# Four rotated heads and twelve through DRAM in a relative-position attention and expert block

## The chip, the cores and the metric

The kernel runs on one Trainium2 chip, as one program on all 8 NeuronCores; each core takes one batch element, and the cores exchange nothing. The metric is the device time in microseconds of the slowest core. A core has five engines with a queue of instructions each: TensorE (PE, with its weight loads shown as PEld), VectorE (DVE), ScalarE (ACT), GpSimd (POOL) and SyncE (SP). SP only issues DMAs here. Work on one engine runs in the order in which it is written; between engines it is ordered by semaphores.

## The reference

For one core x is 512 x 128 (S = 512, D = 128). The input is normalised; the output is x plus a relative-position attention with 16 heads of 8 columns plus a mixture of 8 experts (two chosen for each row).

```python
AC = einsum('bihd,bjhd->bhij', q + u, k)
BD = einsum('bihd,jhd->bhij', q + v, p)      # p = sinusoids @ Wpos
BD = _relative_shift(BD)                     # pad one column, reshape, drop the first row
attn = softmax((AC + BD) / sqrt(d))
out = (attn @ val) @ Wf + bf
...
for e in range(E):                           # cw: weights of the best two experts
    x1, x3 = split(xf @ W13[e])
    out = out + cw[:, e:e+1] * ((silu(x1) * x3) @ W2[e])
```

What matters is the shift of BD. Each head needs its 512 x 512 position scores with row i moved by an amount that depends on i.

## The kernel before, in words

The 16 heads are cut into 64 **units** (`UNITS`), one for each head and each block of 128 query rows (T = 4 blocks). A head gets its shifted position scores in one of two ways.

- **Rotated** heads (`h < NT`, here NT = 8). The shift is put into the query instead of the scores: `angles` (L614, matmuls at L623) projects the query, `turn_products` (L864) multiplies it by cosines and sines on VectorE (L871, L872), `turn_sum` (L364) and `turn_low` (L369) on GpSimd and `turn_high` (L485) on ScalarE split the turned query into two float16 parts. `diagonals` (L626, 24 matmuls at L632 and L635) computes the blocks on the diagonal, which `place_diagonals` (L874, L880 and L883) puts into the tile `placed`; `turned_scores` (L652, 18 matmuls for a head at L661) adds the rest straight into the bank of the content scores.
- Heads **through DRAM** (ND = 16 - NT, here 8). `position_scores` (L594, one matmul for a unit at L602) makes the unshifted scores, `evac_scores` (L478) copies them on ScalarE to the tile `bdw`, `write_scores` (L259) writes the head to DRAM with rows of 513 and `read_scores` (L266) reads it back with rows of 512 into `bdr`, which is the shift. `bdw` and `bdr` have three slots each (WRING, RING): a copy into a slot waits for the write of the head three before, a read for the transposes of the head three before.

A unit then goes through a chain over three engines: content matmul on PE (`content_scores`, L647), add and row maximum on DVE (`add_scores`, L949), exponential on ACT (`softmax_exp`, L494), four 128x128 transposes on PE (`transposes`, L676), copy to float16 on ACT (`evac_high`, L499) and the remainder on DVE (`evac_low`, L956), eight narrow matmuls with the values on PE (`weighted_v`, L689). The experts run between: 24 hidden jobs (`hidden`, L708, with tanh on ACT at L505 and two DVE steps at L987 and L995, splits on GpSimd) and 16 half down-projections (`down`, L720).

All of it is one loop over 66 **steps**, written out by hand on every engine: at step k PE makes the content scores of unit k + 1, the transposes of unit k - 2 and the values of unit k - 4. Tables set the rest: `order_of_heads` (L57) takes two rotated and two DRAM heads in turn in each of four groups; `evac_at` (L81) says at which step which position scores are copied out; `ANGLES_AT` (L68) places the angles of rotated heads 1 to 7 (the diagonals follow three steps later); `JOB_AT`, `DOWN_AT` (L70, L71) place the expert work; `Q_AT`, `K_AT`, `P_AT` (L62) place the projections of later head groups, each a float32 matmul of 512 columns into the one bank `y_ps` (L585, L588, L592), from which ACT (`hold_high`) and DVE (`make_slot`) make the operands. A projection is worth four heads. Before the loop, the operands of head groups 0 and 2 are made and head 0 is rotated.

Angles and diagonals use the same two PSUM banks as the hidden jobs, so `banks_free` (L607) makes them wait for the DVE steps of the last job, and the next job waits until the diagonals are placed.

SP issues everything that is moved, from one queue (L273 to L312): inputs, then in turn a write of scores (which waits for four ACT copies), its read (which waits for the write to land) and the loads of experts 3 to 7 (each of which waits until GpSimd has split the expert three before).

Of the kernel before, what the change touches and what calls it, by code (L numbers as in the profile page):

```python
# [5 lines left out]
ALU = mybir.AluOpType  # L6
# [7 lines left out]
P = 128  # L14
# [7 lines left out]
def build(nc, x, W13, W2, wproj, colsd, rowsd, wf, wpos_t, table, masks, order, trig, encoded, out):  # L22
# [6 lines left out]
    T = S // P  # L29
    HD = 8  # L30
# [13 lines left out]

    NT = 2 * GH
    TG = NT // GH
# [30 lines left out]
    LAST = UNITS + 1  # L77
    W13_AT = {2: 1, 9: 2, 18: 3, 22: 4, 29: 5, 35: 6, 43: 7}
    W2_AT = {5: 0, 13: 1, 20: 2, 26: 3, 32: 4, 38: 5, 45: 6, 53: 7}

    evac_at = {0: 2, 1: 3}  # L81
    for d, first in enumerate((2, 6, 12, 20, 27, 34, 42), start=1):
        for t in range(T):
            evac_at[first + t] = T * d + t

    with ExitStack() as ctx:
# [90 lines left out]
        x1T_ps, x2T_ps, lg_ps, v_ps = bd_ps, y_ps, y_ps, pv_ps  # L177
        p_ps = {2: y_ps, 3: y_ps}
        q_ps = (tp_ps[0], y_ps, tp_ps[1], y_ps)
        k_ps = (pv_ps, y_ps, y_ps, y_ps)  # L180
# [49 lines left out]
        def slots_made(kind, n):  # L230
            return ORDER[kind[0]].index(n) + 1

# [16 lines left out]
        def _(sp):  # L249
# [8 lines left out]

            def write_scores(d):  # L259
                sp.wait_ge(s["bd_out"], T * (d + 1))  # L260
                if d == 0:
                    sp.wait_ge(s["pad_set"], 1)
                sp.dma_start(scratch[d].rearrange("(p w) -> p w", p=P),
                             bdw[:, d % WRING, :, :].rearrange("p t s -> p (t s)")).then_inc(s_written[d % WRING], 16)
# [33 lines left out]
            write_scores(4)  # L298
            read_scores(4)
            load_expert(6)  # L300
            write_scores(5)
            read_scores(5)
            load_expert(7)
            write_scores(6)
            read_scores(6)
            write_scores(7)
            read_scores(7)

# [6 lines left out]
        def _(pool):  # L315
# [76 lines left out]
            def norm_heads(n, last=False):  # L392
                units = GU // 2 if last else GU
                ge(pool, "out_copied", n + 1)
                pool.tensor_tensor(tmp[:, 0:units, :], ob[:, 0:units, 0:HD], ob[:, 0:units, HD:2 * HD],
                                   ALU.add).then_inc(s["out_summed"], 1)
                ge(pool, "out_summed", n + 1)
                ge(pool, "sums_inv", n + 1)
                for i, dst in enumerate((heads0,) if last else (heads0, heads)):
                    u = slice(i * 2 * T, (i + 1) * 2 * T)  # L400
                    pool.tensor_tensor(dst[:, :, 2 * n:2 * n + 2, :].rearrange("p t g d -> p g t d"),
                                       tmp[:, u, :].rearrange("p (g t) d -> p g t d", t=T),
                                       rs[:, u].rearrange("p (g t) -> p g t", t=T).unsqueeze(3).broadcast_to([P, 2, T, HD]),
                                       ALU.mult).then_inc(s["heads_made"], 1)

# [39 lines left out]
        def _(act):  # L445
# [32 lines left out]
            def evac_scores(b):  # L478
# [54 lines left out]
            hold_high(0, "qu")  # L533
            hold_high(2, "qv")
            hold_high(2, "p")
            turn_high(0)
            hold_high(2, "qu")
            act.wait_ge(s["v_mm"], 1)
# [5 lines left out]
            for step in range(0, LAST + 1):  # L544
# [38 lines left out]
        def _(pe):  # L583
# [155 lines left out]
            pe.wait_ge(s["x2Tq_made"], 1)  # L739
            project_q(2)  # L740
            pe.wait_ge(s["wp4_made"], 1)
            project_p(2)
            angles(0)
# [14 lines left out]
            for step in range(0, LAST + 1):  # L758
                for k in due(step, LT, UNITS):
                    if k == 0:  # L760
                        pe.wait_ge(s["slot_qu"], 1)
                    if k == 1:
                        pe.wait_ge(s["slot_qu"], slots_made("qu", 2))
                    transposes(k)
# [25 lines left out]
                if step in Q_AT:  # L790
                    if Q_AT[step] == 3:
                        pe.wait_ge(s["slot_k"], slots_made("k", 2))
                    else:
                        pe.wait_ge(s["y_scaled"], 2)
                    project_q(Q_AT[step])
                if step in K_AT:
                    if K_AT[step] == 2:
                        pe.wait_ge(s["lg_copied"], 1)
                    elif K_AT[step] == 1:
                        pe.wait_ge(s["slot_qu"], slots_made("qu", 1))  # L800
                    else:
                        pe.wait_ge(s["y_scaled"], 4)
                    project_k(K_AT[step])
                if step in P_AT:
                    pe.wait_ge(s["slot_qu"], slots_made("qu", 3))
                    project_p(P_AT[step])
                if step == HEADS0_AT:
                    pe.wait_ge(s["heads_made"], 2 * NG - 1)
                    pe.wait_ge(s["y_scaled"], 2 * E)
                    for t in range(T):  # L810
                        mm = pe.transpose(y_ps[0:D - HW, t * P:(t + 1) * P],
                                          heads0[:, t, :, :].rearrange("p g d -> p (g d)"), idf)
                    mm.then_inc(s["heads0_turn"], 1)
                for kind, what in pieces.get(step, []):
                    if kind == "down":
                        if what == (0, 0):
                            pe.wait_ge(s["slot_p"], slots_made("p", 3))
                        elif what == (1, 0):
                            pe.wait_ge(s["slot_k"], slots_made("k", 1))
                        elif what == (2, 0):  # L820
                            pe.wait_ge(s["slot_k"], slots_made("k", 3))
# [18 lines left out]
        def _(dve):  # L840
# [127 lines left out]
            def norm_last_heads():  # L968
# [49 lines left out]
            V.tensor_tensor(turned_q[:, 0, 1, 0:S], turn_a, turned_q[:, 0, 0, 0:S], ALU.subtract).then_inc(s["angle_lo"], 1)  # L1018
            make_slot(2, "p")
            make_slot(2, "qv")  # L1020
            make_slot(2, "qu")
            dve.wait_ge(s["x_hi"], 1)
# [147 lines left out]
```

## Time and profile before

| | us |
|---|---|
| three runs, slowest core | 221.35, 221.4, 222.24 (median 221.4) |
| profiled execution, span of its slowest core (core 3) | 220.2 |
| spans of the eight cores | 210.9 to 220.2 |
| busy in core 3's span: PE, DVE, ACT, POOL | 183.8, 156.3, 140.1, 125.4 |
| DMA of core 3 | 24.03 MB |

The profile gives the span of a core from its first to its last instruction; the runs' median is 1.2 us longer than the span of the slowest core. All rows below are of that core unless they name another one. Times in windows, chains and timelines are counted from the start of the span. A chain of waits is followed back from the last instruction, at each step to what released it.

### The profile page before, as it was taken

The page shows a single profiled execution, that of the slowest core. Times are in us where ns is not written, and L with a number is a line of the kernel's source. Part 1 is how long each engine was busy: PE and PEld are TensorE (multiplying, and loading weights), DVE is VectorE, ACT ScalarE, POOL GpSimd, SP SyncE. Part 2 cuts the span into 40 slices and gives each one's busy share as a digit, 9 for nine tenths or more (in the row PEclk, how much of TensorE's full clock was granted, in tenths as well). Part 3 has the DMA queues.
Part 4 walks back from the last instruction along what each step waited for, and adds up shares of the span by engine and source line. Part 5 has one row for each costly group of instructions (what it writes and reads, how often), then busy time and mean ns, then how long its engine had stood idle before and what let it go on. Part 6 is the DMA issues. An engine that isn't in the chain of part 4 may idle for free.

```text
span 220.2 us, 4945 instructions; the slowest of 8 cores (210.9 to 220.2 us)
## 1 busy us (share of the span) xinstructions
PE 183.8 (84%) x1716; PEld 124.0 (56%) x1716; DVE 156.3 (71%) x338; ACT 140.1 (64%) x264; POOL 125.4 (57%) x165
## 2 busy tenths in 40 slices
PE   0296999883869995999899988989979999998864
PEld 0142446452248754667547647657567676766653
DVE  0627966886894866687697695876877978779752
ACT  2566444585372886268858776686777875678852
POOL 8373038434253557059798498596985983365210
PEclk9999559998585996799969999999999999999997
DMA  6983016392387543500444345304500450000001
GB/s 134 261 213 124 0 72 124 89 289 42 156 160 130 191 152 139 191 1 3 120 170 191 100 191 193 96 1 194 191 3 0 195 192 3 0 4 0 3 0 48
DMA packets 8175, 24.03 MB, mean 109 GB/s; under 512 B 1176, under 2 KB 4184, under 8 KB 6104
## 3 DMA queue, kind: packets, MB, share of 16 engines
q1 hardware_dynamic: 7864, 23.45, 34.7%
q8 instruction: 14, 0.23, 0.5%
q10 hardware_dynamic: 288, 0.28, 0.5%
q14 instruction: 9, 0.07, 0.2%
HBM read 15.06 MB, written 8.67 MB: 108 GB/s over the span
## 4 chain that ended last, share of the span: by engine, by line
PE 56%; DVE 16%; issue 10%; ACT 8%; POOL 6%; DMA 3%; DVEq 0%; ACTq 0%; POOLq 0%
PE bank L708 11%; PE bank L676 7%; PE bank L661 7%; PE bank L647 6%; PE bank L720 6%; PE bank L632 3%; DVE PTl L956 3%; PE bank L635 3%; PE bank L689 3%; DVE hb L987 3%; DMA acc<-x 3%; ACT hb L505 2%; PE bank L592 2%; PE bank L588 2%; DVE bdr L949 2%
## 5 line engine op out<-in xcount | busy, mean ns | idle before, releaser
L494 ACT ACTIVATE bdr<-bdr,nmax 128x512 f32<-128x512 f32 x64 | 46.2, 723 | 23.3 <-DVE nmax L949 23.0
L956 DVE TENSOR_TENSOR PTl<-bank,PTh 128x512 f16<-128x512 f32 x64 | 43.5, 682 | 3.6 <-ACT PTh L499 3.5
L676 PE MATMUL bank<-tab,bdr 128*128 128x128 f32 x256 | 40.1, 281 | 3.2 <-DVE PTl L956 2.7
L499 ACT ACTIVATE PTh<-bank 128x512 f16<-128x512 f32 x64 | 37.5, 589 | 8.1 <-PE bank L676 7.9
L708 PE MATMUL bank<-xnT,w 128*128 128x512 f16 (+1 forms) x144 | 38.7, 409 | 1.5 <-DVE placed L883 1.2
L676 PEld LDWEIGHTS bank<-tab,bdr 128*128 128x128 f32 x256 | 29.8, 145 | 15.2 <-issue 10.1
L647 PE MATMUL bank<-slot_k,slot_qu 32*128 32x512 f16 x64 | 25.9, 405 | 12.1 <-DVE nmax L949 10.3
L386 POOL TENSOR_SCALAR hh<-hb 128x512 f16<-128x512 f32 (+1 forms) x24 | 14.8, 618 | 29.8 <-DVE hb L995 29.0
L389 POOL TENSOR_TENSOR hl<-hb,hh 128x512 f16<-128x512 f32 (+1 forms) x24 | 27.8, 1158 | 2.0
L949 DVE CUSTOM_DVE_ANT_0 bdr<-bank,placed 128x512 f32<-128x512 f32 x32 | 22.0, 688 | 8.3 <-PE bank L661 8.0
L987 DVE SCALAR_TENSOR_TENSOR hb<-hb,bank 128x512 f32<-128x512 f32 (+1 forms) x24 | 16.5, 685 | 14.4 <-ACT hb L505 14.4
L505 ACT ACTIVATE hb<-bank 128x512 f32<-128x512 f32 (+1 forms) x24 | 14.3, 597 | 19.0 <-PE bank L708 18.5
L708 PEld LDWEIGHTS bank<-xnT,w 128*128 128x128 f16 (+1 forms) x144 | 14.8, 110 | 19.8 <-issue 10.4
L949 DVE CUSTOM_DVE_ANT_0 bdr<-bank,bdr 128x512 f32<-128x512 f32 x32 | 21.9, 684 | 3.9 <-PE bank L647 3.5
L661 PE MATMUL bank<-enc,turned_q 128*128 128x383 f16 (+5 forms) x144 | 22.7, 289 | 0.4 <-DVE turned_q L1018 0.4
L689 PE MATMUL bank<-vv,PTh 128*128 128x17 f16 x256 | 20.8, 171 | 1.2 <-DVE PTl L956 1.1
L483 ACT ACTIVATE bdw<-bank 128x512 f32<-128x512 f32 x32 | 19.1, 599 | 2.9 <-PE bank L602 2.9
L689 PE MATMUL bank<-vv,PTl 128*128 128x17 f16 x256 | 20.5, 170 | 0.0
L689 PEld LDWEIGHTS bank<-vv,PTh 128*128 128x128 f16 x256 | 18.7, 96 | 1.6 <-issue 1.0
L720 PE MATMUL bank<-w,hh 128*128 128x128 f16 (+1 forms) x192 | 18.8, 225 | 0.0
L720 PE MATMUL bank<-w,hl 128*128 128x128 f16 (+1 forms) x96 | 17.8, 224 | 0.0
L367 POOL TENSOR_TENSOR xn<-xn 128x512 f32<-128x512 f32 x7 | 8.9, 1269 | 15.0 <-DVE xn L872 15.0
(131 smaller groups left out, 338.4 us busy)
## 6 DMA issues: line engine op xcount, KB each, us to landing
scratch<-bdw SPq DMA_DIRECT2D x8, 1026.0 KB, 6.6
bdr<-scratch SPq DMA_DIRECT2D x8, 1024.0 KB, 4.9
wstage<-W SPq DMA_DIRECT2D x8, 344.0 KB
w2stage<-W SPq DMA_DIRECT2D x8, 128.0 KB
trig_sb<-trig SPq DMA_DIRECT2D x1, 640.0 KB, 9.3
enc<-encoded SPq DMA_DIRECT2D x1, 513.0 KB, 10.2
w2stage<-W SPq DMA_DIRECT2D x8, 44.0 KB
tab<-table SPq DMA_DIRECT2D x1, 320.0 KB, 6.9
```

Of the source, the lines that this page charges most:

```text
L389: pool.tensor_tensor(hl[0:w, e % 2, f, :], hb[0:w, j % HB, :], hh[0:w, e % 2, f, :], ALU.subtract).then_inc(s["hidden_lo"], 1)
L494: act.activation(e, e, ACT.Exp, bias=nmax[:, k % GU:k % GU + 1], scale=-1.0).then_inc(s["exp_done"], 1)
L499: act.activation(PTh[:, k % PTR, :], turned_bank(k)[:, :], ACT.Copy).then_inc(s["hi_made"], 1)
L647: mm = pe.matmul(ac_ps[:, :], slot["qu"][r, n, t * P:(t + 1) * P], slot["k"][r, n, :], start=True, stop=not turned(k))
L661: mm = pe.matmul(dst, q, e, start=False, stop=(m == len(below + above) - 1))
L676: mm = pe.transpose(turned_bank(k)[:, c * P:(c + 1) * P], scores_of(k)[:, c * P:(c + 1) * P], idf)
L689: mm = pe.matmul(pv_ps[:, i * VC:(i + 1) * VC], pt[:, k % PTR, c * P:(c + 1) * P], vv[:, c, h, 0:VC], start=(m == 0), stop=(m == len(parts ...
L708: mm = pe.matmul(dst[0:w, :], w13[:, wp, e % WR, o + P * f:o + P * f + w], xnT[:, xp, :], start=(m == 0), stop=(m == len(TERMS) - 1))
L720: mm = pe.matmul(y, (hl if hp else hh)[0:w, e % 2, f, t * P:(t + 1) * P], w2[0:w, wp, e % WR, f, :], start=(m == 0), stop=(m == len(parts) ...
L949: V.tensor_tensor_reduce(out=scores_of(k), in0=ac_ps[:, :], in1=moved, scale=-SCALE, scalar=3.0e38, op0=ALU.add, op1=ALU.min, accum_out=nm ...
L956: V.tensor_tensor(PTl[:, k % PTR, :], turned_bank(k)[:, :], PTh[:, k % PTR, :], ALU.subtract).then_inc(s["lo_made"], 1)
L987: V.scalar_tensor_tensor(out=h, in0=h, scalar=1.0, in1=x1_ps[0:w, :], op0=ALU.add, op1=ALU.mult).then_inc(s["gate_done"], 1)
```

## The change

The number of rotated heads goes from 8 to 4 (NT = GH), so twelve heads go through DRAM. The four groups of the order hold 2, 1, 1 and 0 rotated heads and 2, 3, 3 and 4 DRAM heads. Every table is written anew. `write_scores` moves from SP's queue into ScalarE's, behind the exponential of the step that copies a head's last block out; SP keeps reads and loads. Head group 1 takes the place of group 2 before the loop. In the last group the heads that GpSimd and DVE normalise are all DRAM heads, so DVE waits once more for GpSimd there.

```diff
-    NT = 2 * GH
+    NT = GH
...
-    order_of_heads = [h for n in range(NG) for h in (2 * n, 2 * n + 1, NT + 2 * n, NT + 2 * n + 1)]
+    T_OF, D_OF = ((0, 2), (2, 3), (3, 4), (4, 4)), ((0, 2), (2, 5), (5, 8), (8, 12))
+    order_of_heads = [h for t, d in zip(T_OF, D_OF) for h in (*range(*t), *range(NT + d[0], NT + d[1]))]
...
-    ORDER = {"p": (2, 3), "q": (0, 2, 3, 1), "k": (0, 2, 1, 3)}
-    Q_AT, K_AT, P_AT = {6: 3, 14: 1}, {4: 2, 16: 1, 22: 3}, {8: 3}
+    ORDER = {"p": (1, 2, 3), "q": (0, 1, 2, 3), "k": (0, 1, 2, 3)}
+    Q_AT, K_AT, P_AT = {12: 2, 33: 3}, {4: 1, 21: 2, 42: 3}, {14: 2, 35: 3}
...
-    ANGLES_AT = {-1: 1, 7: 2, 13: 3, 23: 4, 29: 5, 39: 6, 45: 7}
+    ANGLES_AT = {-1: 1, 7: 2, 23: 3}
...
-    JOB_AT = (0, 3, 5, 8, 11, 14, 17, 19, 21, 22, 24, 27, 28, 30, 33, 35, 37, 38, 40, 43, 46, 49, 52, 55)
-    DOWN_AT = (10, 12, 18, 20, 25, 27, 31, 34, 37, 40, 42, 44, 50, 52, 59, 61)
+    JOB_AT = (0, 3, 5, 8, 11, 13, 15, 18, 20, 22, 24, 27, 29, 32, 34, 37, 39, 41, 44, 46, 48, 51, 53, 55)
+    DOWN_AT = (9, 11, 17, 19, 23, 25, 30, 31, 38, 40, 45, 47, 52, 54, 58, 60)
...
-    for d, first in enumerate((2, 6, 12, 20, 27, 34, 42), start=1):
+    for d, first in enumerate((2, 9, 13, 18, 25, 30, 34, 38, 42, 46, 50), start=1):
...
-            write_scores(0)
             read_scores(0)
-            write_scores(1)
+            load_expert(3)
             read_scores(1)
-            write_scores(2)
-            load_expert(3)
+            load_expert(4)
             read_scores(2)
-            load_expert(4)
-            write_scores(3)
             read_scores(3)
             load_expert(5)
...
+            def write_scores(d):
+                act.wait_ge(s["bd_out"], T * (d + 1))
+                if d == 0:
+                    act.wait_ge(s["pad_set"], 1)
+                act.dma_start(scratch[d].rearrange("(p w) -> p w", p=P),
+                              bdw[:, d % WRING, :, :].rearrange("p t s -> p (t s)")).then_inc(s_written[d % WRING], 16)
...
                 if step < UNITS:
                     softmax_exp(step)
+                if evac_at.get(step, 0) % T == T - 1:
+                    write_scores(evac_at[step] // T)
...
                 if step in Q_AT:
-                    if Q_AT[step] == 3:
-                        pe.wait_ge(s["slot_k"], slots_made("k", 2))
-                    else:
-                        pe.wait_ge(s["y_scaled"], 2)
+                    pe.wait_ge(s["y_scaled"], 2 if Q_AT[step] == 2 else 8)
                     project_q(Q_AT[step])
...
                 ge(dve, "out_copied", NG + 1)
+                ge(dve, "heads_made", 2 * NG - 1)
```

The remaining lines of the diff renumber waits and slices to fit: the heads of a group are normalised by their counts, and the constants of the rotation are packed for one head group instead of two, which halves the input `wpos_t`.

## Rows read from the trace of the kernel before

**Rows 1.** Windows of core 3: stretch, length, busy us by engine, PEclk, DMA share, GB/s.

```profile
core 3: us, PE busy (x) PEld busy (x) DVE busy (x) ACT busy (x) POOL busy (x), PEclk, DMA share, GB/s
27.00:91.00 64.00, 53.41 (x412) 33.77 (x412) 45.61 (x98) 36.91 (x69) 29.39 (x34) 0.79 0.52 140
53.80:60.60 6.80, 4.70 (x10) 1.67 (x11) 5.73 (x16) 2.30 (x5) 1.26 (x1) 0.50 0.44 154
91.00:209.00 118.00, 109.26 (x1179) 77.34 (x1177) 92.13 (x195) 85.66 (x165) 82.48 (x108) 0.98 0.26 91
195.00:205.00 10.00, 8.72 (x101) 6.16 (x99) 8.53 (x21) 8.40 (x15) 4.96 (x8) 1.00 0.01 2
```

**Rows 2.** The chain of waits, whole span: shares of the span by engine.

```profile
PE 56%; DVE 16%; issue 10%; ACT 8%; POOL 6%; DMA 3%; DVEq 0%; ACTq 0%; POOLq 0%
```

**Rows 3.** Spans and granted TensorE clock of core 3 and its die.

```profile
core 3: 220.2 us, clock 0.915
...
die 0 (median of its cores): 214.1 us, clock 0.946
```

**Rows 4.** Timelines of ACT and PE: start, us, instruction, idle before it.

```profile
100.38 0.60 ACT L499 ACTIVATE PTh<-bank 128x512 f16<-128x512 f32 x1
100.85 0.61 ACT L483 ACTIVATE bdw<-bank 128x512 f32<-128x512 f32 x1
...
55.90 0.60 PE L647 MATMUL bank<-slot_k,slot_qu 32*128 32x512 f16 x1 [3.10 <-DVE nmax L949]
```

**Rows 5.** Pieces of the chain of waits, in time: start, us, what.

```profile
56.51 2.01 PE bank L585 x2
...
86.57 0.32 PE bank L632 x3
...
89.13 1.81 PE bank L592 x2
...
106.35 0.86 PE bank L592 x2
...
132.79 1.23 POOL xn L367
...
134.76 1.10 POOL turned_q L371
...
138.46 0.00 PE bank L602
...
172.50 0.22 PE bank L623 x2
...
178.12 0.60 PE bank L661 x6
178.72 0.17 PE bank L632 x3
...
179.90 0.17 PE bank L635 x3
```

**Rows 6.** Groups by line and form: count, busy us, mean ns, idle before.

```profile
L483 ACT ACTIVATE bdw<-bank 128x512 f32<-128x512 f32 x32 | 19.1, 599 | 2.9 <-PE bank L602 2.9
...
L871 DVE TENSOR_TENSOR xn<-bank,trig_sb 128x512 f32<-128x512 f32 x8 | 5.5, 688 | 1.3 <-PE bank L623 1.3
...
L883 DVE COPY_PREDICATED placed<-trig_sb,bank 128x512 f32<-128x512 int32 x8 | 6.0, 747 | 0.3
```

**Rows 7.** The 64 exponentials (one a step): ns min/median/max, first and last start.

```profile
L494 ACT ACTIVATE bdr<-bdr,nmax x64: 709/722/758, 26.8 to 209.1; 128x512 f32<-128x512 f32 x64
```

**Rows 8.** Writes and reads of scores on SP: ns to issue, us from issue to landing.

```profile
L263 SPq DMA_DIRECT2D scratch<-bdw x8: 319/331/333, 31.3 to 171.2; - x8
...
DMA to landing us min/median/max: 4.6/6.6/10.8
...
L270 SPq DMA_DIRECT2D bdr<-scratch x8: 319/326/332, 39.6 to 175.9; - x8
...
DMA to landing us min/median/max: 4.7/4.9/7.2
```

More of the change, by code:

```diff
@@ L177, in build @@
         x1T_ps, x2T_ps, lg_ps, v_ps = bd_ps, y_ps, y_ps, pv_ps
-        p_ps = {2: y_ps, 3: y_ps}
-        q_ps = (tp_ps[0], y_ps, tp_ps[1], y_ps)
+        p_ps = {1: y_ps, 2: y_ps, 3: y_ps}
+        q_ps = (tp_ps[0], tp_ps[1], y_ps, y_ps)
         k_ps = (pv_ps, y_ps, y_ps, y_ps)
@@ L257, in load_expert @@
                 sp.dma_start(w2stage[0:FW[-1], e % WST, FT - 1, :], W2[e, (FT - 1) * P:F, :]).then_inc(s_w[e], 16)
[L259 to L264, printed above, removed]
             def read_scores(d):
@@ L285, in _ @@
             sp.dma_start(wf_sb[:, :], wf).then_inc(s["wf_in"], 16)
-            write_scores(0)
             read_scores(0)
-            write_scores(1)
+            load_expert(3)
             read_scores(1)
-            write_scores(2)
-            load_expert(3)
+            load_expert(4)
             read_scores(2)
-            load_expert(4)
-            write_scores(3)
             read_scores(3)
             load_expert(5)
-            write_scores(4)
             read_scores(4)
             load_expert(6)
-            write_scores(5)
             read_scores(5)
             load_expert(7)
-            write_scores(6)
             read_scores(6)
-            write_scores(7)
-            read_scores(7)
+            for d in range(7, ND):
+                read_scores(d)
             sp.wait_ge(s["heads_added"], 1)
@@ L398, in norm_heads @@
                 ge(pool, "sums_inv", n + 1)
[L399 to L404, printed above, removed]
+                spans = ((heads0, T_OF[n], 0), (heads, D_OF[n], T_OF[n][1] - T_OF[n][0]))
+                if last:
+                    spans = ((heads, (ND - 4, ND - 2), 0),)
+                for dst, (a, b), at in spans:
+                    if b > a:
+                        u = slice(at * T, (at + b - a) * T)
+                        pool.tensor_tensor(dst[:, :, a:b, :].rearrange("p t g d -> p g t d"),
+                                           tmp[:, u, :].rearrange("p (g t) d -> p g t d", t=T),
+                                           rs[:, u].rearrange("p (g t) -> p g t", t=T).unsqueeze(3).broadcast_to(
+                                               [P, b - a, T, HD]),
+                                           ALU.mult).then_inc(s["heads_made"], 1)
             def add_biases():
@@ L533, in _ @@
             hold_high(0, "qu")
-            hold_high(2, "qv")
-            hold_high(2, "p")
+            hold_high(1, "qv")
+            hold_high(1, "p")
             turn_high(0)
-            hold_high(2, "qu")
+            hold_high(1, "qu")
             act.wait_ge(s["v_mm"], 1)
@@ L739, in _ @@
             pe.wait_ge(s["x2Tq_made"], 1)
-            project_q(2)
+            project_q(1)
             pe.wait_ge(s["wp4_made"], 1)
-            project_p(2)
+            project_p(1)
             angles(0)
@@ L762, in _ @@
                     if k == 1:
-                        pe.wait_ge(s["slot_qu"], slots_made("qu", 2))
+                        pe.wait_ge(s["slot_qu"], slots_made("qu", 1))
                     transposes(k)
@@ L790, in _ @@
                 if step in Q_AT:
-                    if Q_AT[step] == 3:
-                        pe.wait_ge(s["slot_k"], slots_made("k", 2))
-                    else:
-                        pe.wait_ge(s["y_scaled"], 2)
+                    pe.wait_ge(s["y_scaled"], 2 if Q_AT[step] == 2 else 8)
                     project_q(Q_AT[step])
                 if step in K_AT:
-                    if K_AT[step] == 2:
+                    if K_AT[step] == 1:
                         pe.wait_ge(s["lg_copied"], 1)
-                    elif K_AT[step] == 1:
-                        pe.wait_ge(s["slot_qu"], slots_made("qu", 1))
                     else:
-                        pe.wait_ge(s["y_scaled"], 4)
+                        pe.wait_ge(s["y_scaled"], 4 if K_AT[step] == 2 else 10)
                     project_k(K_AT[step])
                 if step in P_AT:
-                    pe.wait_ge(s["slot_qu"], slots_made("qu", 3))
+                    pe.wait_ge(s["slot_qu"], slots_made("qu", P_AT[step]))
                     project_p(P_AT[step])
                 if step == HEADS0_AT:
-                    pe.wait_ge(s["heads_made"], 2 * NG - 1)
+                    pe.wait_ge(s["heads_made"], 2 * (NG - 1))
                     pe.wait_ge(s["y_scaled"], 2 * E)
@@ L815, in _ @@
                     if kind == "down":
[L816 to L821, printed above, removed]
+                        if what in ((0, 0), (2, 0), (5, 0)):
+                            pe.wait_ge(s["slot_k"], slots_made("k", {0: 1, 2: 2, 5: 3}[what[0]]))
+                        elif what in ((1, 0), (4, 0)):
+                            pe.wait_ge(s["slot_p"], slots_made("p", {1: 2, 4: 3}[what[0]]))
                         down(*what)
@@ L1018, in _ @@
             V.tensor_tensor(turned_q[:, 0, 1, 0:S], turn_a, turned_q[:, 0, 0, 0:S], ALU.subtract).then_inc(s["angle_lo"], 1)
-            make_slot(2, "p")
-            make_slot(2, "qv")
-            make_slot(2, "qu")
+            make_slot(1, "p")
+            make_slot(1, "qv")
+            make_slot(1, "qu")
             dve.wait_ge(s["x_hi"], 1)
@@ L1138, in column @@
         return np.asarray(a).reshape(D, 1)
-    NT = 2 * GH
+    NT = GH
     columns = []
```

4 lines of the change are left out of this document (2 added, 2 removed).

## The prediction

> **What bounds the kernel now.** I read the windows first. Of core 3's 220.2 us the loop takes two stretches. In the first, 27 to 91 us, the granted clock is 0.79 and PE is busy 53.4 of 64 us. In the second, 91 to 209 us, the clock is 0.98 and PE is busy 109.3 of 118 us, with VectorE at 92.1 and ScalarE at 85.7 [rows 1]. So PE is nearly solid in the second stretch, but the others are not idle: 78% and 73%. The chain of waits agrees: 56% of it is PE and 16% VectorE; DMA is 3%, which is mostly the first load [rows 2]. The metric is the slowest core; core 3 is 6 us longer than its die's median at a lower clock [rows 3]. Where it loses the clock shows in two rows: PE stood 3.10 us waiting for VectorE's maximum before 55.90 us [rows 4], and the stretch 53.8 to 60.6 us was granted 0.50, which is 1.2 GHz [rows 1].
>
> The sum is made against the 220.2 us of this execution; the median of the runs, 221.4 us, is 1.2 us above it, and I take the difference off the median.
>
> **What leaves PE.** The rotated heads that go are those with angles at steps 13, 29, 39 and 45. A rotated step costs 0.60 us of the chain beyond the content matmul; 16 such steps (20 to 23, 36 to 39, 48 to 55) are 9.6 us, all in the second stretch. The diagonals of one head are eight pieces of 0.17 us, from 178.72 to 180.07 us, so 1.35 us at full clock; the head of step 13 has its own at half clock, from 86.57 to 89.13 us, 2.56 us. That is 3 x 1.35 = 4.1 in the second stretch and 2.56 in the first. Angles are 0.22 us a head where they run beside other work: 0.7 and 0.2 us [rows 5].
>
> **What leaves the others.** GpSimd loses a sum and a split for each head. At 132.79 and 134.76 us they are on the chain, with 1.23 and 1.10 us, and PE's diagonals wait for them [rows 5]. They count between 0 and 4 x 2.33 = 9.3 us; I take the one head seen, 2.3 us, in the second stretch. VectorE loses two products of 0.69 us and two placings, of which the select is 0.75 us [rows 6]; with the other placing at the product's price that is 2.8 us a head, 11.3 in all. I cost it at nothing, as PE covers it: PE is 17 us busier than VectorE in the second stretch. If that cover is gone it is a gain.
>
> **Projections.** Five stood in the first stretch and one in the second; now three and four. One K leaves a half-clock place (1.81 us), one Q leaves the first stretch (at the full price of the same float32 form, 0.86 us), and P moves from 2.01 us at half clock to 0.86 if step 14 runs at full clock: 1.81 + 0.86 + 1.15 = 3.8 us out of the first stretch, 3 x 0.86 = 2.6 us into the second [rows 5]. Q at step 12 now waits for a scaling that ScalarE does late in that same step; behind it on PE stand the next job and P. PE may stand there for up to the 3.10 us seen before 55.90 us [rows 4], or not at all. I count it at zero, since that older stall, at Q and P of steps 6 and 8, goes away in exchange.
>
> **What is added.** Sixteen position matmuls: between 0 and the 0.60 us of a rotated step. At 138.46 us one ends with the content matmul beside it, which reads other partitions, and adds 0.00 us [rows 5]; nearly all new ones have such a partner, so I take 0. Sixteen copies on ScalarE at 0.60 us each [rows 6], 0.47 us from start to start when one follows another (100.38 to 100.85 us) [rows 4]. Twelve DMA issues on ScalarE at 0.33 us, SP's price [rows 8]: 0 if the exponential of 0.72 us [rows 7] still runs meanwhile, 4.0 us if not. Each waits only for copies that stand ahead of that exponential on its own engine, so it adds no wait; behind it in the queue are the operand copies, the float16 copy and the scalings. SP, rid of eight writes, waits for landings as before. VectorE's new wait near the end is for GpSimd work of a half group some four steps older; 0.
>
> So PE's path gets shorter by 2.56 + 0.2 + 3.8 = 6.6 us in the first stretch and by 9.6 + 4.1 + 0.7 + 2.3 - 2.6 = 14.1 us in the second; 20.7 in all.
>
> **What is late next.** ScalarE. In the second stretch it had 85.7 us. Add 16 x 0.47 for copies, 4 x 0.60 for operand copies of three more projections, 8 x 0.33 for issues; take off 3 x 0.60 for the turned queries: 96.4 us. The densest 10 us before, 195 to 205 us, kept it 84% busy, with VectorE at 85% [rows 1]. At 84% the stretch would need 115 us, a gain of 3; if it could be busy throughout, all 14.1 us would come. I take 110.5 us (87%), a gain of 7.5, a little below the middle of the two: the 84% is what three busy engines allowed each other, and PE now has more room. In the first stretch VectorE is busy 5.73 of 6.8 us even where the clock is half [rows 1], so I take three quarters of 6.6, 5.0 us. 221.4 - 12.5 = 208.9, say **209 us**.
>
> **The clock, weighed.** By the rows PE keeps full clock where it is busy 87% (195 to 205 us, 1.00) [rows 1], and my 110.5 us keep it at about that: (109.3 - 14.1 + 2.3) / 110.5 = 88%. So the sum holds no loss. The Trainium skill, TensorE: Matmul & The Clock Gate, section "HAM oscillation — how this bites in real kernels", says that a PE left waiting between bursts falls back to half rate and runs the next burst cold. That speaks against this change, which takes dense PE work away and leaves the waits; with it the sum would be the fourth rival's. The row at 55.90 us and the 0.50 behind it agree with the rule; that the rest of the loop will meet it, no row shows.
>
> **Rivals.**
> 1. All of PE's relief is collected: ScalarE and VectorE keep up as they do in bare steps. 221.4 - 20.7 = 200.7 us. For: PE is 93% busy in the second stretch. Against: three engines would all stand near 90%. Chance 0.13.
> 2. ScalarE becomes the bound at the 84% seen: 3 us from the second stretch and half of 6.6 from the first, 215 us. For: copies, issues and operand copies all land on it. Chance 0.17.
> 3. Scores land late, and the time is longer than before. A DRAM head's last copy is at step f + 3 and its first add at f + 10, seven steps. Steps took (209.1 - 26.8) / 63 = 2.9 us [rows 7], and would take 2.7: 18.9 us. Write and read took 6.6 + 4.9 at the median, 10.8 + 7.2 = 18.0 us at worst [rows 8], one in flight at a time. Now a head's read shares the engines with the next head's write and a load. From 18.9 us on, each of the eight heads from d = 4 makes VectorE wait; at 21 us it is 2.1 x 8 = 17 us, 226 us. The Trainium skill, DMA: Bandwidth & Descriptors, section "Issuing engines are not separate DMA queues", says that DMAs of several issuing engines run on the same DMA engines and interleave, so that the second queue saves only issue time. No row here has two such queues in flight. Against the rival: the median pair has 7 us to spare, and DMA was 26% busy in the second stretch [rows 1]. Chance 0.13.
> 4. The clock falls more often on the slowest core. A stretch like 53.8 to 60.6 us does in 6.8 us what full clock does in half, so costs up to 3.4; four more give 209 + 4 x 3.1 = 221.4 us, no change. Against: fewer projections in the first stretch. Chance 0.07.
>
> **The numbers.** My forecast has 0.50. A measurement of this kernel tells about 0.5% from no change. Faster: forecast, rivals 1 and 2, 0.80; same: rival 4, 0.07; slower: rival 3, 0.13. The range must leave out no more than 0.20, which is rivals 3 and 4; it reaches from rival 1's 201 to 218, beyond rival 2's 215 by the 3.1 us of one clock stretch.
>
> **What would show it.** Right: second stretch some 7 us shorter with ScalarE near 87% and ScalarE's or VectorE's waits in the chain in place of the rotation's lines; ScalarE's write issues at 0.33 us; no idle time of VectorE put down to reads; the half-clock stretch at steps 7 and 8 gone. Wrong: VectorE's add waits for reads (rival 3); ScalarE's share at 84% or its issues near 1 us (rival 2); more granted 0.50 after 91 us (rival 4); or diagonals and rotated steps whose place is taken by waits of the same length.

## The result and the profile after

The change made the kernel slower: 236.3 us at the median of five executions (232.7 to 243.0) against 221.4 us, a ratio of 1.0575 with a 95% interval of 1.045 to 1.070. The predicted 209.0 us and the range of 201 to 218 us are both missed, on the other side of the kernel before. (In some executions of every kernel here the cores of one die run at a lower clock and take some per cent longer; ratios leave those out, medians and the spans of values below hold them.) The profiled execution took 232.7 us, and its slowest core is core 5.

The windows of core 5, with columns as in [rows 1]: the two stretches, then two in which the engines stand still and two behind them.

```profile
27.00:91.00 64.00, 56.42 (x514) 35.74 (x512) 49.58 (x110) 43.73 (x84) 34.50 (x42) 0.90 0.55 137
91.00:205.00 114.00, 86.07 (x808) 57.29 (x808) 69.26 (x146) 76.11 (x147) 63.39 (x87) 0.86 0.71 169
...
140.00:156.00 16.00, 4.23 (x46) 2.76 (x44) 2.13 (x7) 3.75 (x9) 3.09 (x3) 0.68 0.58 118
156.00:162.00 6.00, 6.00 (x53) 4.66 (x52) 4.17 (x9) 4.46 (x10) 4.14 (x7) 0.71 0.57 235
...
184.00:206.00 22.00, 14.11 (x133) 9.71 (x131) 10.83 (x23) 11.12 (x23) 8.68 (x14) 0.81 0.79 198
206.00:214.00 8.00, 6.89 (x62) 5.21 (x63) 4.44 (x12) 4.68 (x9) 3.26 (x6) 0.71 0.00 1
```

The second stretch was PE-bound before [rows 1]. Now no engine is near full in it: PE has 86 of 114 us, ScalarE 76, VectorE 69. What grew is the DMA share, 0.26 to 0.71, at 169 GB/s. From 140 to 156 us even PE has 4 of 16 us, and right behind each standstill the granted clock is 0.71, a mix of 2.4 and 1.2 GHz.

The waits of core 5 (us in total, times, longest) and the chain by engine:

```profile
ACT bdr L493 <- DVE nmax L943: 43.4, 31, 11.9
...
PE bank L648 <- DVE nmax L943: 27.3, 14, 11.8
...
DVE bdr L943 <- issue: 22.1, 2, 13.8
```

```profile
PE 39%; issue 19%; DVE 18%; ACT 11%; DMA 8%; POOL 2%; DVEq 0%; ACTq 0%
```

PE's share of the chain is down from 56% [rows 2] to 39%. ScalarE and PE wait for VectorE's sum L943, and the sum itself stands twice for 22.1 us in all. "Issue" means that the profile names no releaser; the timeline of VectorE shows which sums these are, and the transfers say what they waited for.

```profile
154.53 0.69 DVE L943 CUSTOM_DVE_ANT_0 bdr<-bank,bdr 128x512 f32<-128x512 f32 x1 [13.77 <-issue]
...
202.67 0.69 DVE L943 CUSTOM_DVE_ANT_0 bdr<-bank,bdr 128x512 f32<-128x512 f32 x1 [8.30 <-issue]
```

These are the first sums of DRAM heads 6 and 10 (steps 40 and 56). Single writes (L481) and reads (L264) of core 5, cut out by windows, each with its us from issue to landing: write 6 is issued at 123.4 us and takes 13.0; its read (first below) follows at once, while the write of head 7 (second) is in flight; the last two are the write and the read of head 10:

```profile
L264 SPq DMA_DIRECT2D bdr<-scratch x1: 335/335/335, 136.5 to 136.5; - x1
DMA to landing us min/median/max: 17.9/17.9/17.9
...
L481 ACTq DMA_DIRECT2D scratch<-bdw x1: 327/327/327, 135.0 to 135.0; - x1
DMA to landing us min/median/max: 17.7/17.7/17.7
...
L481 ACTq DMA_DIRECT2D scratch<-bdw x1: 326/326/326, 179.5 to 179.5; - x1
DMA to landing us min/median/max: 15.1/15.1/15.1
...
L264 SPq DMA_DIRECT2D bdr<-scratch x1: 320/320/320, 194.6 to 194.6; - x1
...
DMA to landing us min/median/max: 7.9/7.9/7.9
```

136.5 + 17.9 = 154.4 us: the sum starts at 154.53. For head 10, 179.5 + 15.1 = 194.6, and 194.6 + 7.9 = 202.5: the sum starts at 202.67. So both standstills are late scores, the third rival. A head's pair took 30.9 and 23.0 us. Over all twelve heads the groups that answer to [rows 7, 8] read:

```profile
L493 ACT ACTIVATE bdr<-bdr,nmax x64: 713/722/755, 26.8 to 219.8; 128x512 f32<-128x512 f32 x64
...
L481 ACTq DMA_DIRECT2D scratch<-bdw x12: 326/326/333, 31.4 to 188.8; - x12
...
DMA to landing us min/median/max: 7.2/10.5/17.7
...
L264 SPq DMA_DIRECT2D bdr<-scratch x12: 319/328/336, 39.0 to 200.4; - x12
...
DMA to landing us min/median/max: 4.8/6.6/17.9
```

An issue on ScalarE is 0.33 us, as predicted. The write's median is 10.5 us where [rows 8] had 6.6, and both worst cases are near 18 us where they had 10.8 and 7.2.

### The profile page after: what moved, and what is told of

Same layout as the page of the kernel before. It is cut to its first block, busy times and chain, and to the rows that moved or that the text cites. A ratio compares the mean times of both kernels' runs of the same rounds, so it can differ in the third digit from the quotient of the medians.

```text
span 230.9 us, 4607 instructions; the slowest of 8 cores (219.7 to 230.9 us)
## 1 busy us (share of the span) xinstructions
PE 177.3 (77%) x1558; PEld 117.0 (51%) x1558; DVE 146.8 (64%) x323; ACT 146.1 (63%) x277; POOL 115.0 (50%) x157
## 4 chain that ended last, share of the span: by engine, by line
PE 39%; issue 19%; DVE 18%; ACT 11%; DMA 8%; POOL 2%; DVEq 0%; ACTq 0%
PE bank L709 8%; PE bank L677 7%; DMA scratch<-bdw 6%; PE bank L721 5%; PE bank L648 5%; DVE PTl L950 4%; DVE bdr L943 4%; DVE hb L982 3%; PE bank L662 3%; ACT hb L504 2%; DMA acc<-x 2%; PE bank L690 2%; ACT bdr L493 2%; PE bank L589 2%; ACT PTh L498 2%
## 5 line engine op out<-in xcount | busy, mean ns | idle before, releaser
L943 DVE CUSTOM_DVE_ANT_0 bdr<-bank,bdr 128x512 f32<-128x512 f32 x48 | 32.8, 684 | 32.7 <-issue 22.1
L677 PE MATMUL bank<-tab,bdr 128*128 128x128 f32 x256 | 44.2, 301 | 4.0 <-DVE PTl L950 3.6
L709 PE MATMUL bank<-xnT,w 128*128 128x512 f16 (+1 forms) x144 | 42.1, 437 | 1.6 <-DVE placed L877 0.8
L677 PEld LDWEIGHTS bank<-tab,bdr 128*128 128x128 f32 x256 | 33.3, 158 | 18.3 <-issue 9.0
L475 ACT ACTIVATE bdw<-bank 128x512 f32<-128x512 f32 x48 | 28.6, 598 | 4.0 <-PE bank L603 4.0
L982 DVE SCALAR_TENSOR_TENSOR hb<-hb,bank 128x512 f32<-128x512 f32 (+1 forms) x24 | 16.4, 685 | 12.7 <-ACT hb L504 12.7
L648 PEld LDWEIGHTS bank<-slot_k,slot_qu 32*128 32x128 f16 x64 | 5.9, 92 | 34.6 <-DVE nmax L943 26.7
L721 PE MATMUL bank<-w,hh 128*128 128x128 f16 (+1 forms) x192 | 20.6, 237 | 0.6 <-ACT ysb L467 0.6
L603 PE MATMUL bank<-slot_p,slot_qv 32*128 32x512 f16 x48 | 20.5, 431 | 0.5 <-ACT bdw L475 0.4
L721 PE MATMUL bank<-w,hl 128*128 128x128 f16 (+1 forms) x96 | 19.6, 237 | 0.0
L367 POOL TENSOR_TENSOR hb<-hb,x3c 88x512 f32<-88x512 f32 x8 | 10.1, 1266 | 18.4 <-ACT x3c L510 18.4
## 6 DMA issues: line engine op xcount, KB each, us to landing
scratch<-bdw ACTq DMA_DIRECT2D x12, 1026.0 KB, 10.5
enc<-encoded SPq DMA_DIRECT2D x1, 513.0 KB, 10.3
```

The lines of the kernel that those rows point to most:

```text
L648: mm = pe.matmul(ac_ps[:, :], slot["qu"][r, n, t * P:(t + 1) * P], slot["k"][r, n, :], start=True, stop=not turned(k))
L677: mm = pe.transpose(turned_bank(k)[:, c * P:(c + 1) * P], scores_of(k)[:, c * P:(c + 1) * P], idf)
L709: mm = pe.matmul(dst[0:w, :], w13[:, wp, e % WR, o + P * f:o + P * f + w], xnT[:, xp, :], start=(m == 0), stop=(m == len(TERMS) - 1))
L721: mm = pe.matmul(y, (hl if hp else hh)[0:w, e % 2, f, t * P:(t + 1) * P], w2[0:w, wp, e % WR, f, :], start=(m == 0), stop=(m == len(parts) ...
L943: V.tensor_tensor_reduce(out=scores_of(k), in0=ac_ps[:, :], in1=moved, scale=-SCALE, scalar=3.0e38, op0=ALU.add, op1=ALU.min, accum_out=nm ...
L982: V.scalar_tensor_tensor(out=h, in0=h, scalar=1.0, in1=x1_ps[0:w, :], op0=ALU.add, op1=ALU.mult).then_inc(s["gate_done"], 1)
```

## The experiments

Theories: the scores are late because a head's chain of copy, write and read is too long for its seven steps (L) or because the bytes take too long at any lead (R); the second queue is to blame (Q); the compute side or the clock is (C); a read beside a write is (M).

**Is the sum for the engines right?** The changed kernel with little or half of the score traffic: from the fourth DRAM head on only 128 columns, or 1024 in the second kernel, are written, and as many read. The rest is left out.

```diff
...
-                act.dma_start(scratch[d].rearrange("(p w) -> p w", p=P),
-                              bdw[:, d % WRING, :, :].rearrange("p t s -> p (t s)")).then_inc(s_written[d % WRING], 16)
+                n = T * (S + 1) if d < RING else 128
+                act.dma_start(scratch[d].rearrange("(p w) -> p w", p=P)[:, 0:n],
+                              bdw[:, d % WRING, :, :].rearrange("p t s -> p (t s)")[:, 0:n]).then_inc(s_written[d % WRING], 16)
```

> The change with short transfers: from the fourth DRAM head on only 128 of 2052 columns of a partition are written and read back, so most position scores of nine heads are left out and what stands in their place is old data. Every instruction, wait and issue stays. L and Q: the loss goes; 203 to 213 us, near the 209 us of the prediction if its sum over the engines was right, no wait of VectorE for reads, granted clock after 91 us above 0.95. C: 225 us or more, as ScalarE's issues and the clock are untouched.

> The change with half of each transfer from the fourth DRAM head on: 1024 of 2052 columns of a partition written and read back unshifted, so half the shifted scores of nine heads are left out. Theory R (rate: a core gets some 170 GB/s when all eight move scores, and the bytes decide): the loss goes nearly all, 208 to 214 us, writes near 6 us. Theory M (mixing: a write and a read in flight together slow each other, whatever their size): part of the loss stays, 214 to 224 us, and a write that meets a read still takes 8 us or more.

Measured: 208.1 us (207.8 to 208.3) with 128 of 2052 columns, 209.9 us (208.9 to 212.6) with half. No wait of VectorE for a read is left in the first. Its exponentials, and its window from the middle of step 17, which is where 91 us lay before, to its last exponential:

```profile
L498 ACT ACTIVATE bdr<-bdr,nmax x64: 714/722/753, 25.9 to 195.0; 128x512 f32<-128x512 f32 x64
```

```profile
79.80:195.00 115.20, 103.39 (x1035) 71.27 (x1033) 84.53 (x182) 91.81 (x180) 74.03 (x101) 0.94 0.17 28
```

Without late scores the changed kernel is the predicted 209 us within 1 us (by two misses that cancel, as told below); a step is (195.0 - 25.9) / 63 = 2.7 us. The clock in that window, 0.94, stays under the 0.95 that was expected. C falls as the cause of the loss. Half the bytes are enough to lose the lateness.

**Chain or bytes?** All bytes are moved, but a read fetches the scores of three heads earlier (so the sum gets another head's scores), and thus never waits for a write that is still in flight. The change itself was run again, on another chip than this kernel.

```diff
-                ge(sp, s_written[d % WRING], 16 * (d // WRING + 1))
+                src = d if d < RING else d - RING
+                ge(sp, s_written[src % WRING], 16 * (src // WRING + 1))
...
```

> The change with full traffic but without the chain from write to read: from the fourth DRAM head on the read fetches the scores written three heads earlier, which have long landed, so it starts as soon as its slot is free (the scores of nine heads are those of another head; SP waits for all writes at the end). L as a chain of two latencies: 209 to 218 us, the waits of VectorE nearly gone. L as a rate (the 2 MB of a head and the loads don't fit the time of four steps): 225 us or more, writes still 10 us or more. Q: 225 us or more. C: 225 us or more.

> The change itself once more, beside the three others and the kernel before on one chip. All theories: 230 to 240 us here. Against it stands the kernel with the writes back on SP's queue, 226.8 us on its chip: if two queues cost by themselves (Q2), this one is 6 us or more above that; if the two chips differed, it comes out near 227 us.

Measured: 218.9 us (217.7 to 220.2) with the older scores; the change again 230.5 us, ratio 1.061 (1.047 to 1.076). So the chain is worth some 11.6 us of the 22.4 between 230.5 and 208.1 (the two were on different chips), and the mere traffic the other 10.8: with the read no longer behind its write, both take longer still (medians 14.6 and 16.0 us), and VectorE still waits 12.4 us for reads that land just before the sum. Neither L nor R holds alone.

**The queue.** Writes back on SP's queue, each ahead of its read; the same with each write held until the read ahead of it has landed (the wait on the read below is in that kernel alone); and the kernel before with its writes on ScalarE's queue, twice.

```diff
+            def write_scores(d):
+                sp.wait_ge(s["bd_out"], T * (d + 1))
+                if d:
+                    sp.wait_ge(s_read[(d - 1) % RING], 16 * ((d - 1) // RING + 1))
...
+            write_scores(7)
             read_scores(7)
```

> The change with only its queue undone: the twelve writes of scores go back to SP's queue, each ahead of its own read. Theory L (late scores: twelve heads with seven steps between last copy and first add are too close together for the write, the read and the loads that now overlap, whatever the queue): still slower than before, 228 to 242 us, VectorE's add still stands for reads by more than 10 us. Theory Q (two queues: reads and writes interleaved from two queues slow each other; in one queue they follow each other): 207 to 214 us, writes back near 5 us and reads near 5 us. Theory C (compute: ScalarE's longer queue and the lower clock, not the transfers): 228 to 242 us with hardly any wait for reads.

> The writes on SP's queue as in the first experiment, and each write also waits until the read of the head before has landed, so that a write and a read of scores are never in flight together; all bytes move, the output is the reference's. M: each takes about 5 us again, a head's pair 10 to 10.5 us instead of 11.6, and the time falls below the 226.8 us of the first experiment, to 216 to 222 us. R: the pair still needs 11.5 us or more, as the added landing times are not hidden, and the time is 226 to 234 us.

> The kernel before with only the queue changed: its eight writes issued by ScalarE behind the exponential, reads and loads left on SP in their order. L: 219 to 223 us, no difference, since its heads have up to fourteen steps from last copy to first add and transfers rarely meet. Q: 224 to 230 us, as overlapping transfers of two queues land late here too. C: 221 to 224 us.

> The kernel before, with eight rotated heads, its writes of scores issued by ScalarE (a run of it gave 218.3 beside 220.8 us), now with an interval that can tell 1 per cent. Theory Q (the queue of its own is worth something by itself, since a read no longer stands behind a write in SP's order): 0.985 to 0.995 of the kernel before. Theory N (nothing: no read of the kernel before was late): 0.995 to 1.005.

Measured: 226.8 us (224.0 to 227.4) on one queue, still slower than before; 230.3 us (226.2 to 232.0) one at a time. The waits of the one-queue run:

```profile
DVE bdr L956 <- issue: 11.7, 5, 3.3
...
DVE bdr L956 <- DMA bdr<-scratch: 7.4, 3, 3.6
```

The lateness is there with one queue, spread over eight short waits in place of two long ones and one of 1.5 us. So the second queue is not what makes scores late. Between 226.8 us and the 230.5 and 236.3 us of the change lie 4 and 10 us, but the runs were not all on one chip, and the second run of the change came out neither near 227 us nor 6 us or more above it: what the queue is worth in the change stays open. M falls as the main cause: with the read kept off the write, the write's medians on the eight cores are 6.9 to 9.3 us where one queue had 9.2 to 11.4, but not the 5 us that M expects, and the time is no shorter. The kernel before with ScalarE's queue gave 218.3 beside 220.8 us at the median of one run, and a ratio of 1.010 (1.002 to 1.018) in the other, slower than either theory had it: no gain from the queue is shown there, and a loss of up to 1.8% is not excluded.

**Which of the two transfers?** Full writes with small reads (the first line below, in the read), and the reverse (the second, in the write). Left out, from the fourth DRAM head on: 1920 of 2048 columns of the reads, or 1924 of 2052 of the writes (the full reads then fetch one of the first three heads).

```diff
+                n = 128 if d >= RING else T * S
...
+                n = T * (S + 1) if d < RING else 128
```

> The change with full writes and short reads (64 KB instead of 1024 KB from the fourth DRAM head on; most position scores of nine heads are left out), about the bytes of the half transfers, but in one direction. M: writes land in 5 to 6 us and the time is 208 to 211 us, at or below that of the half transfers. R: as the half transfers within 1.5 us, writes 6 to 8 us. If writes to DRAM are slow by themselves: writes stay at 9 us or more and the time at 215 us or more.

> From the fourth DRAM head on 128 of 2052 columns are written, and the read has its full size but takes the scores of one of the first three heads; it still waits for the small write of its own head. The counterpart of the run with full writes and small reads (213.1 us). Theory R (the bytes of the pair decide): reads of 5 to 6 us and 208 to 213 us. Theory W (reads are what is dear: a full read gets slow by itself when all cores read): reads of 7 us or more, waits of VectorE for reads, 215 us or more.

Measured: 213.1 us (208.9 to 215.2) and 209.5 us (207.0 to 210.0). Full reads alone stay at medians of 5.1 to 5.9 us on the eight cores. Full writes alone had 9.9 us on core 0 and 7.1 us on core 3 (5.7 to 10.1 on all), within none of the bounds expected, and one wait of 4.2 us on the slowest core came of it. It is the pair that is too long. Of the two, the write stretches without the other; a read got as long as the 17.9 us of head 6 only where full writes run too.

**Whose traffic is it?** On other cores than core 3 the kernel before has these medians (its DMA issues, cores 0 and 3):

```profile
core 0 of [0, 1, 2, 3, 4, 5, 6, 7], span 213.9 us
...
scratch<-bdw SPq DMA_DIRECT2D x8, 1026.0 KB, 8.3
...
core 3 of [0, 1, 2, 3, 4, 5, 6, 7], span 220.2 us
...
scratch<-bdw SPq DMA_DIRECT2D x8, 1026.0 KB, 6.6
```

Each core's times count from its own start, and the traces don't show how far apart two cores start. Counted so, cores 0 and 1 issue their first writes at 30.2 and 29.6 us and their last at 165.0 and 164.5; core 3 issues its last at 171.2 us, 5.9 us behind core 2. In the pairs 0 and 1, 6 and 7 the counts stay within 1.2 us, and the medians of the write are 7.8 to 8.4 us; in 2 and 3, 4 and 5 they are up to 5.9 us apart, and the medians are 5.3 to 6.8. That suggests that a write is slow when the neighbour's runs beside it. So the changed kernel was run on one core, and on two neighbours (RUN is 1 and 2). One or two of the eight batch elements are computed; the rest of the output is filled with a constant.

```diff
...
-    maps = [{"x": np.ascontiguousarray(x[b]), **given} for b in range(NCORES)]
+    maps = [{"x": np.ascontiguousarray(x[b]), **given} for b in range(RUN)]
...
```

> The changed kernel on core 0 alone (one batch element; the other seven elements of the output are filled from a constant tile, 7 transfers of 256 KB that are issued behind the last read of scores). Theory N (the writes and reads are slow because another core moves its own at the same time): writes of 4.5 to 5.5 us, reads of 4.5 to 5 us, no wait of VectorE for a read, and 204 to 210 us, the compute sum. Theory S (one core's own transfers, a write, a read and the loads of weights on its two queues, get in each other's way): writes of 8 us or more and waits for reads here too, 218 us or more.

> The same on cores 0 and 1 alone (two batch elements, 3 filled elements for each). Theory P (the two cores of a neighbouring pair slow each other): writes of 7.5 us and more when both write at the same time, growing as with all eight, and waits for reads: 216 us or more. Theory D (it takes all the cores of a die or of the chip): writes of 4.5 to 6 us, no waits for reads, 204 to 211 us.

Measured: one core 203.9 us (201.4 to 206.5); two neighbours 234.0 us (231.5 to 239.2), which is the time of all eight. One core alone, its writes and its reads:

```profile
DMA to landing us min/median/max: 5.1/5.5/6.8
...
DMA to landing us min/median/max: 4.7/4.9/6.5
```

Core 0 of two, its writes and its reads, and what its VectorE waited for:

```profile
DMA to landing us min/median/max: 9.9/13.1/15.8
...
DMA to landing us min/median/max: 5.2/6.7/15.7
```

```profile
DVE bdr L946 <- DMA bdr<-scratch: 14.9, 1, 14.9
...
DVE bdr L946 <- issue: 12.4, 2, 7.9
```

The same program, the same bytes: the write has a median of 5.5 us with the neighbour silent and 13.1 us with it running (10.6 on core 1), and the waits come and go with that. Six further cores add nothing that these runs can tell, which speaks for the pair; two cores that are not neighbours were not run, so that any second core would do the same is not excluded. The Trainium skill, HBM Reference, section "Specifications (TRN2)", says that the two cores of a domain share its bandwidth, about 358 GB/s for each when both stream. That neighbours share agrees with these runs. The figure by itself doesn't explain the slow transfers: core 0 of the two moved 161 GB/s over its second stretch, with the DMA share at 0.67, and core 5 of all eight moved 114 GB/s, at a share of 0.70, in the 17.9 us (136.5 to 154.4) of head 6's read. What stretches a transfer at such rates stays open.

**More lead.** Four read buffers in place of three, copies of the scores begun up to five steps earlier, all bytes kept. To make room, the last group's projections of Q and P come six steps earlier, two down-projections two steps later, and some reads ahead of the loads of weights.

```diff
-    WRING, RING = 3, 3
+    WRING, RING = 3, 4
...
-    for d, first in enumerate((2, 9, 13, 18, 25, 30, 34, 38, 42, 46, 50), start=1):
+    for d, first in enumerate((2, 7, 12, 17, 21, 25, 29, 33, 37, 42, 46), start=1):
...
```

> All bytes and all the work of the change; only the order is laid anew: four read buffers in place of three, the copies of the scores start at steps 7, 12, 17, 21, 25, 29, 33, 37, 42, 46 (change: 9, 13, 18, 25, 30, 34, 38, 42, 46, 50), so that a score of the second stretch is written 8 to 12 steps ahead of its use where the change has 7. Theory L (each score is late by its own chain of copy, write and read, and more steps ahead of it cure that): the waits of VectorE for reads go, and the time falls to that of the run whose reads took older scores, 218.9 us, or somewhat below: 214 to 221 us. Theory R (the pair of transfers takes longer than four steps whatever stands ahead of it, so a lead is only used up, head by head): the waits stand later, at the last heads, and the time stays at 224 us or more. Theory C (the moved projections and copies cost PE and ScalarE as much as they free): no waits for reads, yet 222 us or more.

Measured: 226.2 us at the median (220.7 to 229.1), with no interval to be had. On the slowest core of the profiled one, VectorE waits for a read once:

```profile
DVE bdr L944 <- DMA bdr<-scratch: 5.1, 1, 5.1
```

```profile
scratch<-bdw ACTq DMA_DIRECT2D x12, 1026.0 KB, 12.7
bdr<-scratch SPq DMA_DIRECT2D x12, 1024.0 KB, 7.8
```

No core waits more than 7.9 us for reads, where core 5 of the change waited 23.6; the writes did not get shorter, with medians of 8.9 to 12.7 us on the eight cores for 8.9 to 11.4. At the median, lead buys back 4 us of the 230.5, the older scores 11.6; neither is shown to beat the kernel before.

**Fewer bytes, with the whole computation.** Position scores kept in half precision from the copy to the sum, in the change and in the kernel before.

```diff
-        scratch = nc.dram_tensor("scratch", [ND, S * (S + 1)], F32).ap()
+        scratch = nc.dram_tensor("scratch", [ND, S * (S + 1)], F16).ap()
...
-        bdw = sb("bdw", [P, WRING, T, S + 1])
+        bdw = sb("bdw", [P, WRING, T, S + 1], F16)
+        bdh = sb("bdh", [P, RING, T, S], F16)
...
-                    moved = scores_of(k)
+                    moved = bdh[:, d % RING, t, :]
```

> The change, with the position scores kept in half precision on their way (copy, DRAM and read buffer in 2 bytes; the sum with the content scores, the exp and all else as before): both transfers of a head halve. Theory R and theory L agree: no late reads, 207 to 212 us, as the run with half the columns (209.9 us) had it, and below the kernel before. Theory C (a copy to, or a sum from, 2 bytes is dearer on ScalarE or VectorE, or packets of half the size take as long): 215 us or more; the exps, the copies and the sums would then show it in the mean of one.

> The kernel before, eight rotated heads, with its position scores kept in half precision on their way as in the faster version of the change. Theory R (half the bytes help only where transfers were late, and none was late before): 0.985 to 1.005 of the kernel before, so that the gain of the faster version is the rotated steps that it drops. Theory B (half the bytes are worth something to any kernel here, by the clock or by the ports): 0.98 or less.

Measured: the change with half-precision scores has a ratio of 0.952 (0.928 to 0.977) to the kernel before, with 212.6 us at the median (207.4 to 214.0) and 207.8 us in its profiled execution: a version that beats both. The kernel before with them has 1.004 (0.998 to 1.011): nothing. The transfers and the two instructions that touch 2 bytes, in the change:

```profile
scratch<-bdw ACTq DMA_DIRECT2D x12, 513.0 KB, 4.9
bdh<-scratch SPq DMA_DIRECT2D x12, 512.0 KB, 3.5
```

```profile
L944 DVE CUSTOM_DVE_ANT_0 bdr<-bank,bdh 128x512 f32<-128x512 f32 x48 | 32.7, 682 | 7.1 <-PE bank L649 6.5
...
L476 ACT ACTIVATE bdw<-bank 128x512 f16<-128x512 f32 x48 | 28.7, 601 | 3.4 <-PE bank L604 3.4
```

At 601 and 682 ns the copy and the sum cost what they cost in 4 bytes, 598 and 684 ns in the change. So the gain is the dropped rotations, which show once the pair of transfers fits.

## Why the prediction was wrong

**The step that failed** is the one that counted writes, reads and their sharing at nothing ("SP, rid of eight writes, waits for landings as before"), and with it the condition of rival 3. The mechanism of that rival is what happened: write, then read, against seven steps (eight for head 5). Its price was taken from core 3, 6.6 + 4.9 us [rows 8], "7 us to spare". That median mixes two cases: core 3's first four writes took 7.4 to 10.8 us, its last four, by when it issued 5.4 us and more behind core 2 in the cores' own counts, 4.6 to 5.7. Core 0 had 8.3 + 6.2 us in that same trace, before a single head was added. But 14.5 us too is less than the 18.9 of seven steps: what no row of the kernel before held is how far more traffic stretches each transfer. With twelve heads the medians of the write are 8.9 to 11.4 us on the eight cores, and the pair of head 6 took 30.9 us on core 5, of which seven steps were to cover 18.9. "DMA was 26% busy" spoke against the rival and was no evidence: one core alone has 0.54 (77.4 to 188.5 us) with writes of 5.5 us, core 0 of two has 0.67 with 13.1 us.

**Rival 3's size** was too small as well: 17 us over eight heads, 226 us. On core 5 VectorE stood 22.1 us for two heads; and each standstill was followed by a lower clock, 0.71 in the windows behind both. So what rival 4 feared came behind the waits: from step 18 to the last exponential core 5 has 0.84, where the small scores have 0.94 and before had 0.98 [rows 1]. The chain-free and the traffic-free kernel split the loss in about equal halves, but the share of the clock in them was not separated.

**The first stretch** gave more than its 5.0 us. Step 18, the first to start behind 91 us, began 67.1 us after step 0 on core 3 before, 55.0 us on core 5 after and 54.7 us on the slowest core with small scores: 12.4 us. Of these, 5.0 us are what core 3 took longer than core 0 (62.1 us) for the same work before, at a clock of 0.79 in this stretch [rows 1] where core 0 had 0.89; the change had 0.90, small scores 0.94 (all 27 to 91 us). No term of the sum held that; rival 4 looked at the clock for a loss alone. Core 0 had 7.7 us to gain by its 54.4 us with small scores, for the 6.6 us of PE's terms.

**The second stretch** without late scores gave less than its 7.5 us. Steps 18 to 63 took 115.2 us on core 3 before and 114.3 us on the slowest core with small scores, at a clock of 0.94 for 0.98; core 0 with small scores took 111.6 us at 0.97, and one core alone, at 0.98, 110.2 us. So the time goes with the clock; that the clock is the whole of the difference is not shown. The prediction took full clock from a row where PE was busy 87%; on the slowest core with small scores PE was busy 90% and had 0.94. ScalarE is busy 80% (91.8 of 115.2 us, from the middle of step 17) and, on one core alone, 82% (91.4 of 111.1). The 87% of the sum held eight issues of 0.33 us, which busy time leaves out; with them the shares are 82% and 85%. So ScalarE is at the second rival's 84%, and its work was some 2 us less than the sum's 96.4. That the total with small scores, 208.1 us, is so near the forecast is luck, two misses that cancel: 12.4 + 0.9 us for 5.0 + 7.5 (cut at the forecast's 91 us, the middle of step 17, it is 10.3 + 2.9). After, the same steps took 138.0 us, 23.7 more than with small scores, which is where the time went.

**The issues** on ScalarE cost 0.33 us each, as taken. Moving the writes to a queue of their own gave nothing on which two runs agree. The rule that the prediction cited from the Trainium skill, DMA: Bandwidth & Descriptors, section "Issuing engines are not separate DMA queues", agrees with that.

## What to carry to other kernels

Before more is sent through DRAM, read the transfer's time on every core, not on the slowest one: here the medians of one execution lay between 5.3 and 8.4 us. Compare a chain of write and read with its lead at the worst of these, and don't take even that for the price under more traffic: 14.5 us on core 0 would have passed, and the pair then took up to 30.9. Such a price has to be run: here the changed kernel showed it on two neighbouring cores, and did not on one. A median with spare time on one core is no cover, and neither is a low DMA share. Where the chain doesn't fit, halving its bytes may cure at once what another choice of queue only spreads and an earlier start only eases.

## What was not expected of the hardware

A 1026 KB write took 5.1 to 6.8 us on one core by itself, and 9.9 to 15.8 us on core 0 with only core 1 running the same program; two neighbours alone were as slow (234.0 us) as eight cores (230.5 and 236.3). A 1024 KB read beside such a write took 17.9 us while its core moved 114 GB/s. The ScalarE copy to 2 bytes and the VectorE sum from 2 bytes kept their 4-byte durations, so that half precision saved transfer time and nothing else.
